# A decoder layer on eight cores: the Hadamard features of one slot turned through HBM instead of on TensorE

### Which function is being tuned?

```python
def act_quant(x): scale = 128 / clip(max(abs(x), axis=-1), 1e-5); return clip(round(x * scale), -128, 127) / scale
def weight_quant(w): scale = 1 / clip(mean(abs(w)), 1e-5); return clip(round(w * scale), -1, 1) / scale
def bitlinear(x, w): return act_quant(x) @ weight_quant(w).T
def ffn(x, w_gate, w_up, w_down):                      # (4, 512, 512); 2048 features inside
    inner = silu(bitlinear(x, w_gate)) * bitlinear(x, w_up)
    return bitlinear(fwht(inner), w_down)              # fwht: Hadamard matrix of 2048, over sqrt(2048)
x = layernorm(x + attention(x, w_qkv, w_o))            # causal, 16 heads of 32
x = layernorm(x + x @ softmax(query @ key.T).T)        # query, key = ctx @ Wq.T + bq, ctx @ Wk.T + bk
x = layernorm(x + ffn(x, w_gate, w_up, w_down))
```

### What was edited?

For slot 0, `h1` is one matmul per quarter, with the matrix of 128 as the stationary operand, and its result is copied to `y1` without reordering. Four transfers write `y1` of slot 0 to HBM (`staged`), and four read it back turned into `shuffled`, in pieces of 512 bytes; they stand on SyncE's queue behind the loads of `down`. `t2` of slot 0 is gone, and `h2` reads `shuffled`. The matrix in `h2` and the rows of `down` change their order to suit. The factors of the quantization are formed from the mean of the weights (`mean_part`) with fewer steps on VectorE. A fourth block of five filler matmuls (`warm`) stands between the first chunk of v and that of k. The list of steps has a new order throughout, and other copies are VectorE's (`DVE_TURNS`).

```diff
-WARM = (10, 5, 5)
+WARM = (10, 5, 5, 5)
-    c[:, H16:H16 + P] = np.kron(hadamard(FT), np.eye(P // FT))
+    c[:, H16:H16 + P] = np.kron(np.eye(P // FT), hadamard(FT))
...
     do(at(M1, "v", 1, parts=4)[0:1], at(S0, "v", 2, parts=4)[0:1], at(S1, "v", 3, parts=4)[0:1])
-    do(at(O0, "k", 0, parts=4)[0:1], at(O1, "q", 0, parts=4)[0:1], ("warm", 1), ("x_split", 1), ("wv_split", 1))
+    do(("warm", 3), at(O0, "k", 0, parts=4)[0:1], at(O1, "q", 0, parts=4)[0:1], ("warm", 1), ("x_split", 1), ("wv_split", 1))
...
+    do(at(S1, "up", 0, 3), at(S0, "x2qT", 1), ("silu", 0, 2), at(W0, "h1", 0, 0), at(O1, "gate", 1, 0))
+    do(("scaled", 0, 3), ("silu", 0, 3), ("inner", 0, 2), ("inner", 0, 3), ("x_factors", 1), at(S0, "h1", 0, 1))
+    do(at(O0, "h1", 0, 2), ("abs", 2, 2), at(W1, "h1", 0, 3), at(M1, "factor", 1), ("scaled", 1, 0))
+    do(at(S0, "gate", 1, 1), at(M0, "up", 1, 0), at(S1, "gate", 1, 2), ("scaled", 1, 1), ("silu", 1, 0))
+    do(at(M1, "up", 1, 1), ("silu", 1, 1), ("inner", 1, 0), ("abs", 2, 3), ("scaled", 1, 2), ("silu", 1, 2))
+    do(at(W1, "gate", 1, 3), ("inner", 1, 1), at(S1, "up", 1, 2), ("scaled", 1, 3), at(M0, "total", 2), ("scale", 2))
+    do(("silu", 1, 3), at(W1, "up", 1, 3), ("inner", 1, 2), ("inner", 1, 3), ("t_round", 2, 1), ("t_round", 2, 0))
+    do(("t_clip", 2, 0), ("t_clip", 2, 1), at(W0, "h1", 1, 0), at(M1, "h1", 1, 1), ("t_round", 2, 2))
+    do(at(O0, "h1", 1, 2), at(O1, "h1", 1, 3), ("y_max", 0, 0), ("y_max", 0, 1), at(S0, "h2", 0, 0), ("y_max", 0, 2))
+    do(at(O0, "h2", 0, 1), at(W0, "h2", 0, 2), ("y_max", 0, 3), ("t_round", 2, 3), at(O1, "h2", 0, 3))
...
+            for n in range(NS):
+                wait_emptied(sp, ("h1", 0, n))
+                sp.dma_start(staged[:, 4 * n:4 * n + 4, :],
+                             y1[0][:, n * 512:(n + 1) * 512].rearrange("p (t k) -> p t k", t=4)).then_inc(staged_written, 16)
+            sp.wait_ge(staged_written, 16 * NS)
+            by_block = staged.rearrange("(b j) t k -> (j t) b k", b=FT)
+            for n in range(NS):
+                sp.dma_start(shuffled[:, 4 * n:4 * n + 4, :], by_block[:, 4 * n:4 * n + 4, :]).then_inc(shuffle_landed[n], 16)
...
-                    act.copy(y1[s][:].rearrange("p (b t j) -> p t b j", b=FT, t=FT)[:, 4 * n:4 * n + 4],
-                             src[:, :].rearrange("p (t b j) -> p t b j", t=4, b=FT)).then_inc(emptied[bank], 1)
+                    if s == 0:
+                        act.copy(y1[0][:, n * 512:(n + 1) * 512], src[:, :]).then_inc(emptied[bank], 1)
+                    else:
+                        act.copy(y1[1][:].rearrange("p (b j t) -> p t b j", b=FT, t=FT)[:, 4 * n:4 * n + 4],
+                                 src[:, :].rearrange("p (t b j) -> p t b j", t=4, b=FT)).then_inc(emptied[bank], 1)
...
-                    link(dve.reciprocal(w_inv[:, k:k + 1], w_scale[:, k:k + 1]))
+                    link(dve.tensor_scalar(mean_part[:, k:k + 1], m, 1.0 / QB, None, ALU.mult))
...
-                    link(dve.tensor_scalar(c(1), c(1), QB, None, ALU.mult))
-                    link(dve.reciprocal(c(2), c(1)))
-                    link(dve.tensor_scalar(c(3), c(2), w_inv[:, 0:1], None, ALU.mult))
-                    dve.tensor_scalar(factor_diag[:, s, :], ident[:], c(3), None, ALU.mult).then_inc(factor_ready, 1)
+                    dve.tensor_scalar(factor_diag[:, s, :], ident[:], c(0), mean_part[:, 0:1], ALU.mult, ALU.mult).then_inc(factor_ready, 1)
...
-                    for j in range(4):
-                        ins = pe.matmul(out[:, j * P:(j + 1) * P], innerT[:, n, j * P:(j + 1) * P], h128, start=True, stop=True)
+                    if s == 0:
+                        ins = pe.matmul(out[:, :], h128, innerT[:, n, :], start=True, stop=True)
+                    else:
+                        for j in range(4):
+                            ins = pe.matmul(out[:, j * P:(j + 1) * P], innerT[:, n, j * P:(j + 1) * P], h128, start=True, stop=True)
...
-                    wait_emptied(pe, ("t2", s, n))
+                    if s == 0:
+                        pe.wait_ge(shuffle_landed[n], 16)
+                    else:
+                        wait_emptied(pe, ("t2", s, n))
                     for j in range(4):
-                        ins = pe.matmul(out[:, j * P:(j + 1) * P], y1T[:, n % 2, j * P:(j + 1) * P], h16, start=True, stop=True)
+                        turned = shuffled[:, 4 * n + j, :] if s == 0 else y1T[:, n % 2, j * P:(j + 1) * P]
+                        ins = pe.matmul(out[:, j * P:(j + 1) * P], turned, h16, start=True, stop=True)
...
-    down = np.asarray(L0_ffn_w_down).T.reshape(FT, FT, P // FT, D).transpose(1, 0, 2, 3).reshape(FF, D)
+    down = np.asarray(L0_ffn_w_down).T.reshape(FT, FT, P // FT, D).transpose(1, 2, 0, 3).reshape(FF, D)
```

More of the change, by code:

```diff
@@ L126 @@
 CHOICE = ("abs", "t_round", "e_norm", "pt", "v", "aT", "x1T", "x2qT", "h1", "t2", "yT", "factor", "k_out", "q_out", "xproj")
-DVE_TURNS = {('aT', 0), ('aT', 1), ('aT', 3), ('abs', 0, 0), ('abs', 0, 1), ('e_norm', 0), ('e_norm', 1), ('e_norm', 2), ('e_norm', 3), ('factor', 1), ('h1', 0, 3), ('k_out', 1), ('k_out', 2), ('pt', 0, 0, 0), ('pt', 0, 1, 0), ('pt', 0, 1, 1), ('pt', 0, 1, 2), ('pt', 1, 1, 1), ('pt', 1, 1, 2), ('pt', 1, 1, 3), ('pt', 2, 0, 1), ('pt', 2, 1, 1), ('pt', 2, 1, 3), ('pt', 3, 0, 0), ('q_out', 2), ('q_out', 3), ('t2', 1, 2), ('t_round', 0, 0), ('t_round', 0, 1), ('t_round', 0, 3), ('t_round', 2, 0), ('t_round', 2, 2), ('v', 2), ('v', 3), ('x2qT', 0), ('xproj', 0), ('yT', 1, 0)}
+DVE_TURNS = {('aT', 3), ('abs', 0, 1), ('e_norm', 0), ('e_norm', 1), ('e_norm', 2), ('e_norm', 3), ('h1', 0, 2), ('h1', 0, 3), ('k_out', 1), ('k_out', 3), ('pt', 0, 0, 0), ('pt', 0, 0, 1), ('pt', 0, 1, 0), ('pt', 0, 1, 1), ('pt', 0, 1, 3), ('pt', 1, 0, 0), ('pt', 1, 0, 1), ('pt', 1, 1, 1), ('pt', 1, 1, 2), ('pt', 2, 0, 0), ('pt', 2, 0, 1), ('pt', 2, 1, 0), ('pt', 2, 1, 3), ('pt', 3, 0, 1), ('q_out', 0), ('q_out', 2), ('q_out', 3), ('t_round', 0, 1), ('t_round', 0, 3), ('t_round', 2, 0), ('t_round', 2, 2), ('v', 0), ('v', 1), ('v', 2), ('v', 3), ('x1T', 0), ('x1T', 1), ('x2qT', 0), ('xproj', 0), ('xproj', 1), ('yT', 0, 3), ('yT', 1, 0)}
 def layer_steps():
@@ L166, in layer_steps @@
     do(at(M1, "v", 1, parts=4)[0:1], at(S0, "v", 2, parts=4)[0:1], at(S1, "v", 3, parts=4)[0:1])
-    do(at(O0, "k", 0, parts=4)[0:1], at(O1, "q", 0, parts=4)[0:1], ("warm", 1), ("x_split", 1), ("wv_split", 1))
+    do(("warm", 3), at(O0, "k", 0, parts=4)[0:1], at(O1, "q", 0, parts=4)[0:1], ("warm", 1), ("x_split", 1), ("wv_split", 1))
     do(("w_split", 1), at(M0, "v", 0, parts=4)[1:2], at(M1, "v", 1, parts=4)[1:2], at(S0, "v", 2, parts=4)[1:2])
     do(at(S1, "v", 3, parts=4)[1:2], at(O0, "k", 0, parts=4)[1:2], at(O1, "q", 0, parts=4)[1:2], ("warm", 2))
-    do(at(M1, "v", 1, parts=4)[2:3], at(M0, "v", 0, parts=4)[2:3], ("wv_split", 2), ("x_split", 2), ("w_split", 2))
@@ L171, in layer_steps @@
[L171 to L215, removed]
@@ L216, in layer_steps @@
-    do(("t_round", 2, 2), ("t_round", 2, 3), at(S1, "h2", 0, 1), ("t_clip", 2, 2), ("t_clip", 2, 3))
-    do(at(M1, "t2", 0, 3), at(S0, "h1", 1, 2), ("y_max", 0, 1), ("y_max", 0, 2), at(W1, "h1", 1, 3), ("y_max", 0, 3))
-    do(("y_scale", 0), at(O0, "h2", 0, 2), at(W0, "h2", 0, 3), at(W1, "t2", 1, 0), at(M1, "t2", 1, 1))
-    do(("y_round", 0, 0), at(W1, "h2", 1, 0), ("y_round", 0, 1), ("y_round", 0, 3), ("y_cast", 0, 0))
-    do(("y_round", 0, 2), at(S0, "t2", 1, 2), ("y_cast", 0, 1), at(M0, "h2", 1, 1), at(M1, "t2", 1, 3))
@@ L221, in layer_steps @@
-    do(at(S0, "h2", 1, 2), at(O1, "yT", 0, 0), at(S1, "yT", 0, 1), ("y_max", 1, 0), ("y_max", 1, 1), ("y_cast", 0, 2))
-    do(at(W0, "h2", 1, 3), ("y_cast", 0, 3), ("y_max", 1, 2), ("y_max", 1, 3), at(O1, "yT", 0, 2), ("y_scale", 1))
-    do(at(O0, "yT", 0, 3), ("y_round", 1, 0), ("y_round", 1, 1), ("y_cast", 1, 0), ("y_cast", 1, 1))
-    do(at(M1, "down", 0, 1, parts=4)[0:2], at(S1, "down", 0, 0, parts=4)[0:3], at(M1, "down", 0, 1, parts=4)[2:3])
-    do(at(O1, "yT", 1, 0), at(S1, "down", 0, 0, parts=4)[3:4], ("y_round", 1, 2), ("y_cast", 1, 2), ("y_round", 1, 3))
@@ L226, in layer_steps @@
-    do(("y_cast", 1, 3), at(M1, "down", 0, 1, parts=4)[3:4], ("out", 0, 0), ("out", 0, 1), ("out", 1, 0))
-    do(at(S0, "yT", 1, 1), at(W1, "down", 1, 1, parts=4)[0:1], ("out_norm", 0), at(O1, "yT", 1, 2), at(M0, "yT", 1, 3))
-    do(("out", 1, 1), at(O0, "down", 1, 0, parts=4), ("out_norm", 1), at(W1, "down", 1, 1, parts=4)[1:4])
+    do(at(M0, "v", 0, parts=4)[2:3], ("x_split", 2), ("wv_split", 2), at(O1, "q", 0, parts=4)[2:3])
+    do(at(O0, "k", 0, parts=4)[2:3], at(M1, "v", 1, parts=4)[2:3], ("w_split", 2), at(S1, "v", 3, parts=4)[2:3])
@@ new lines, in layer_steps @@
+    do(("x_split", 3), ("wv_split", 3), ("w_split", 3), at(S1, "v", 3, parts=4)[3:4], at(M1, "v", 1, parts=4)[3:4])
+    do(at(O0, "k", 0, parts=4)[3:4], at(O1, "q", 0, parts=4)[3:4], ("q_out", 0), ("k_out", 0))
```

(80 more changed lines are left out.)

### What did one profiled run look like?

One profiled execution on the slowest core, in us unless ns is written; L12 is line 12 of the kernel. 1 busy time (PEld: TensorE's weight loads), 2 busy tenths in 40 slices (PEclk: granted clock), 3 DMA queues, 4 the chain that ended last, 5 costly groups with the idle time before them and its releaser, 6 DMA issues.

```text
span 144.2 us, 3285 instructions; the slowest of 8 cores (141.7 to 144.2 us)
## 1 busy us (share of the span) xinstructions
PE 133.8 (93%) x1234; PEld 106.4 (74%) x1234; DVE 107.0 (74%) x218; ACT 101.4 (70%) x184; POOL 2.8 (2%) x10
## 2 busy tenths in 40 slices
PE   7849999999999999998999999989999999999940
PEld 7729888775757687966477385838999999899930
DVE  0337842089977997878779887899998879886871
ACT  4265623366988696868689878999898798588700
POOL 0000000000000000000000010002000000000011
PEclk9995999999999999999999999999999999999995
DMA  4999989999995000191000591002940000000012
GB/s 135 221 322 309 314 288 361 329 316 348 345 329 193 2 0 0 45 377 60 0 0 0 141 382 68 0 2 41 370 177 5 0 0 5 0 0 5 0 69 77
DMA packets 5054, 20.32 MB, mean 141 GB/s; under 512 B 816, under 2 KB 1072, under 8 KB 3376
## 3 DMA queue, kind: packets, MB, share of 16 engines
q1 hardware_dynamic: 5040, 20.12, 41.7%
HBM read 19.60 MB, written 0.52 MB: 140 GB/s over the span
## 4 chain that ended last, share of the span: by engine, by line
PE 81%; DMA 5%; DVE 4%; issue 3%; ACT 3%; SPq 1%; POOLq 0%; POOL 0%; ACTq 0%; DVEq 0%
PE banks L974 10%; PE banks L922 8%; PE banks L848 6%; PE banks L850 6%; PE banks L849 6%; PE banks L996 5%; PE banks L950 5%; PE banks L986 5%; PE banks L960 5%; PE banks L909 5%; DMA w_raw<-w_qk 5%; PE banks L932 4%; PE banks L912 3%; PE banks L890 2%; PE banks L886 2%
## 5 line engine op out<-in xcount | busy, mean ns | idle before, releaser
L510 ACT ACTIVATE exps<-banks,neg_max 128x512 f32<-128x512 f32 (+1 forms) x32 | 18.2, 580 | 7.8 <-DVE neg_max L680 7.8
L680 DVE TENSOR_REDUCE neg_max<-banks 128x2 f32<-128x1024 f32 (+1 forms) x16 | 14.7, 953 | 7.1 <-PE banks L912 7.1
L922 PE MATMUL banks<-ident,exps 128*128 128x128 f32 x96 | 13.4, 276 | 0.6 <-ACT exps L510 0.6
L848 PE MATMUL banks<-xT_lo,wqkv_hi 128*128 128x512 f32 (+1 forms) x32 | 12.1, 377 | 2.0 <-DVE wqkv_lo L590 2.0
L922 PEld LDWEIGHTS banks<-ident,exps 128*128 128x128 f32 x96 | 10.8, 140 | 3.2 <-issue 2.8
L590 DVE TENSOR_TENSOR wqkv_lo<-w_raw,wqkv_hi 128x512 fp32r<-128x512 f32 (+1 forms) x8 | 7.6, 957 | 6.4 <-ACT wqkv_hi L462 5.5
L850 PE MATMUL banks<-xT_hi,wqkv_hi 128*128 128x512 f32 (+1 forms) x32 | 11.0, 343 | 0.0
L849 PE MATMUL banks<-xT_hi,wqkv_lo 128*128 128x512 f32 (+1 forms) x32 | 10.9, 340 | 0.0
L996 PE MATMUL banks<-hadamards,y1T 128*128 128x128 f32 x64 | 8.5, 279 | 0.3 <-ACT y1T L564 0.3
L863 PE MATMUL banks<-ones 128*128 128x128 f32 x40 | 7.8, 372 | 1.1 <-DVE ones L597 1.1
L848 PEld LDWEIGHTS banks<-xT_lo,wqkv_hi 128*128 128x128 f32 x32 | 6.0, 189 | 3.6 <-DVE wqkv_lo L590 2.5
(11 more groups left out here) (144 smaller groups left out, 308.6 us busy)
## 6 DMA issues: line engine op xcount, KB each, us to landing
gate_raw<-gate SPq DMA_DIRECT2D x4, 1024.0 KB, 16.5
up_raw<-up SPq DMA_DIRECT2D x4, 1024.0 KB, 20.0
down_raw<-down SPq DMA_DIRECT2D x4, 1024.0 KB, 7.8
w_raw<-w_qk SPq DMA_DIRECT2D x4, 512.0 KB, 9.0
x_raw<-x_T SPq DMA_DIRECT2D x4, 256.0 KB, 8.3
w_raw<-w_v SPq DMA_DIRECT2D x4, 256.0 KB, 8.4
wo_raw<-w_o SPq DMA_DIRECT2D x1, 1024.0 KB, 6.2
ctx_raw<-ctx_T SPq DMA_DIRECT2D x1, 512.0 KB, 12.0
```

Source lines behind the costliest of these rows:

```text
L510: act.activation(exps[s][:, j, :], src[:, 0:Q if s == 0 else T], ACT.Exp, bias=neg_max[:, g, s, j:j + 1], accum_out=sums_of[:, g, s, j:j + ...
L680: dve.tensor_reduce(neg_max[:, g, s, j - 1:j + 1], every_bank[:, QUAD[j - 1]:QUAD[j] + 1, 0:Q if s == 0 else T], AX_X, ALU.max, negate=Tru ...
L848: pe.matmul(out, lhs[0], rhs[1], start=start, stop=False)
L922: ins = pe.transpose(out[:, at:at + P], exps[s][:, j, pos * P:(pos + 1) * P], ident[:])
```

### How long did it take before?

| | |
|---|---|
| time, median of 3 runs | 151.53 us (151.42 to 151.72) |
| profiled execution | 146.0 us, span of its slowest core 144.2 us |
| spans of the eight cores | 141.7 to 144.2 us |
| TensorE matmul (PE) busy | 133.8 us, 93% of the span |
| VectorE (DVE) busy | 107.0 us, 74% |
| ScalarE (ACT) busy | 101.4 us, 70% |
| all loads and stores | 20.32 MB, 141 GB/s over the span |

### Faster or slower?

Faster: a run takes 2.7% less time than it did.

| | before | changed |
|---|---|---|
| time, median | 151.47 us (146.29 to 151.72, 4 runs) | 142.23 us (141.66 to 142.74, 4 runs) |
| ratio, undisturbed executions | 1 | 0.9729, 95% interval 0.9678 to 0.978 |
| profiled execution / span of its slowest core | 146.0 / 144.2 us | 141.7 / 139.9 us |
| median span of the eight cores | 142.0 us | 139.6 us |
| TensorE matmul busy | 133.8 us, 93% | 131.9 us, 94% |

The ratio rests on about 146.2 us for the kernel before, because its executions near 151.5 us had, as far as recorded, cores of one die at a lowered clock (0.93 on two cores in one of 151.4 us), and on the chip of the first four experiments cores 0 to 3 had a lowered clock, mostly 0.96 to 0.98, in nearly every execution of every kernel, so there cores 4 to 7 are read.

What follows compares the result with a forecast made beforehand. TensorE was taken to bound the kernel almost throughout. Gains of 1.8 (transposes), 0.2 (wider h1) and 0.5 us (fillers) made 2.5 us, less 0.3 us for a new wait: about 149.3 us, between 147.3 and 151.3 us.

Steps and rivals of the forecast that it cites:

- TensorE is the limit: Whole kernel: TensorE busy 133.8 of 144.2 us; copies and longer factor chains leave ScalarE and VectorE, which are not the limit.
- Four transposes fewer: Slot 0, t2: its four transposes leave TensorE; two took 0.88 us together, so four free 1.77 us.
- the wider first step: Slot 0, h1: four steps become one 512-wide matmul each, 0.86 us instead of 0.91 us, another 0.2 us.
- The trip takes 6 to 10 us: Slot 0, h1 to h2: copy, store and read through HBM, behind about 10 us of TensorE steps; little or no wait.
- less 0.3 us for a wait: No fixed place: 0.3 us taken off the gain for a new wait here or there.
- the slower rival: h2 of slot 0 waits for a read landing 5 us late: about 154 us; chance of any slower result 0.13.
- The new order is worth nothing: List of steps: the sum gave the order no gain; it only supplied about 10 us of work during the trip.
- Fillers: 0.5 us of a possible 1 us: Wait of 2.0 us ahead of the first k step: five more fillers may hold the clock, counted 0.5 us.

Runs made afterwards that it cites:

- the first four experiments: Changed kernel without fillers, 143.21 us; kernel before with only the fillers added, 147.46; changed kernel with the HBM trip undone, 145.54; with trip and fillers undone, 144.95.

### Why was the prediction right in direction and short in size?

The kernel became faster by 2.7% (ratio 0.9729, 95% interval 0.9678 to 0.978), 4.0 us of 146.2 us. The forecast was 149.3 us of 151.5 us, a ratio of 0.985 and a gain of 2.2 us. The main cause is TensorE time on every core: the stretch from the first score matmul of the attention to the last output step fell from 113.8 to 110.8 us. Of these 3.0 us the trip through HBM gives 1.7 us and the new order, with its new split of copies, 1.3 us. On top, none of the cores read fell behind at a lowered clock once the fillers were in, which is worth about 1 us on the slowest core by an estimate.

- *TensorE is the limit, so a change counts by the TensorE time it removes.* This held but for one place. With the longer factor chains put back alone on VectorE, the kernel took 142.4 us against 142.3 us beside it. ScalarE's copies of slot 1's h1, which the new layout made 0.5 us longer each, did show: a weight load of h2 waited 0.2 us for one of them.
- *Four transposes fewer free 1.77 us, the wider first step 0.2 us.* With the trip undone alone, the stretch grew from 110.8 to 112.5 us, so both together are worth 1.7 us. The transposes gave what was forecast, 1.79 us from start to start of the matmuls. The wide matmul was mis-sized: it measured 0.88 us against 0.91 us, 0.1 us in all. Its price of 0.86 us had been read from a part of a row; the whole row, four 512-wide float32 matmuls of the mixing, took 3.67 us, 0.92 us each. The other 0.2 us went to the wait of h2 for ScalarE's longer copies: h2 of both slots took 7.56 us with the trip and 7.38 us without.
- *The trip takes 6 to 10 us and hides behind about 10 us of other work, less 0.3 us for a wait.* The hiding held. From the first store's issue (103.0 us) to the last read's landing (at the latest 117.1 us) the trip took up to 14 us, longer than forecast, because the four stores go out only as their quarters are copied, the reads start only when all four have landed (3.0 to 3.7 us after issue), and a read of 256 KB in 512-byte pieces landed 3.2 to 5.7 us after its issue. TensorE had other matmuls until 116.0 us and then took up the turned features with no recorded wait for them. So the slower rival, in which h2 of slot 0 waits for a late read, did not come about. The 0.3 us for a new wait had no named place; new waits of 0.3 us (for a copy on VectorE) and 0.2 us (for ScalarE's longer copies) did come, neither of them for the trip.
- *The new order is worth nothing.* This was the failed step: the sum had no term for it. With trip and fillers both undone, the new order left the stretch at 112.5 us against 113.8 us, 1.3 us on each of four cores. Of the waits of TensorE in the attention and the mixing, 0.6 us for an exponential on ScalarE and 0.5 us ahead of the mixing went, and 0.3 us for a copy on VectorE came: 0.8 us of the 1.3 us. The rest is too small in single instructions to be named. Whether the order of the steps or the new split of copies between ScalarE and VectorE did it was not tried apart; the short factor chains did not.
- *Fillers: 0.5 us of a possible 1 us.* The mechanism, holding the clock, is borne out; that it acts on single cores only was not foreseen. On the median core they are worth nothing: with the trip undone its span is 140.8 us with them and 140.7 us without. They act on the core whose first k weights are ready late. One such core of the kernel before waited 2.0 us, then worked at half clock until about 15 us and reached the attention at 27.2 us instead of 24.9 to 25.8 us. With the fillers, and only the trip undone, a core that waited 2.0 us at the same place kept its full clock.

  Counted over all kernels and executions read, 16 of 124 core executions without the fillers ended 1.3 us or more over the median at a mean clock of 0.977 to 0.988, and none of 144 with them. In two of the 16 a trace shows the fall itself; of the others only span and mean clock are on record. Cores that are 1.2 to 1.6 us late at a clock of 0.995 or more occur with the fillers too (7 of the 144), so they hold the clock and do not bring the weights earlier.

  Since the slowest of eight cores counts, it is enough that one falls: in five executions of the kernel before with such a core the slowest was 1.6 to 1.9 us over the median core and the time 145.8 to 146.4 us, in the one without 144.8 us; in eight executions of the changed kernel the slowest was 0.3 to 1.4 us over the median. The difference of about 1 us is an estimate from these spans. Put alone into the kernel before, the fillers left the time at 147.5 us against 147.3 us, where other cores set it, so their share of the time was not measured by itself.

The terms therefore read: 1.7 us trip, 1.3 us order, and about 1 us of clock on the slowest core, near the 3.8 us between 146.1 and 142.3 us on one chip. The forecast had 2.0, 0.0, 0.5 and a loss of 0.3 us. Without the order's 1.3 us the gain would have been about 2.7 us, near the 2.2 us that were forecast.

### What carries over to other kernels?

On an engine that is busy 93% of the span, moving a layout change from it to idle transfer queues pays nearly what its instructions took, if the consumer can be put behind enough independent work: here a trip of 14 us cost no wait of its own. Look at what the new layout asks of the other engines: here it made four copies on ScalarE nearly twice as long, and one of them held the consumer up by 0.2 us. With many cores judge by the slowest one: look at the granted clock core by core, and fill a wait that precedes its fall, even if the median core gains nothing. And when a diff reorders all steps, give the order a term of its own, with the waits of the limiting engine that the profile lists as a first size: here they made up 0.8 us of the 1.3 us.
